# Routing three groups of three blocks, reading the table's columns in five parts, and normalising the second batch on ScalarE

## The chip, the cores and the metric

One core of one Trainium2 chip. The time is the device time of one execution of the whole kernel in microseconds; the figure compared is the median of several executions.

## What is computed

A decoder layer over 4 x 512 tokens of 512 elements, in float32, in three stages, each with its own layer normalisation and residual:

```python
x = x + hgrn_attention(layernorm(x))          # stage 1: gates, a scan along the sequence, rms, Wo
x = x + token_experts(layernorm(x), ids)      # stage 2: 4 experts, chosen by token id; silu(x W) * (x W) W
x = x + moe(layernorm(x))                     # stage 3: 8 experts, the 2 best by gate product, gelu, biases
# stage 3
gate_score, gate_idx = top_k(softmax(x @ gate_w), 2)
combine = sum over k of gate_score / sum * onehot(gate_idx) * alpha
out = sum over experts of combine * (gelu(x @ fc1[e] + b1[e]) @ fc2[e] + b2[e])
```

## The kernel before

Every engine runs its own program in order; semaphores join them. Products are made of three float16 or float32r matmuls of 512 columns (high and low halves; lines 691 to 695), so a block of 128 rows by one 512 x 512 matrix is twelve matmuls.

**Stage 1** goes by batch b of four and, in a batch, by units e of four. In batch 0 VectorE also routes stage 2 (place2, slots2, onehots2, experts_of_blocks2, token_rows2) and normalises the rows of batch 1 in place (norm, line 1215): tile 0 in beside_sigmoid, tiles 1 and 2 in beside_square, tile 3 in beside_projection of unit 2, before low_raw(3). TensorE turns the normalised rows in between(1), after all units of batch 0, and then needs row2_done from token_rows2 (line 785).

**Stage 2** works on NB2 = 19 blocks j of 128 rows, sorted by expert. A block's rows are gathered by GpSimd (gather2, three blocks ahead), turned, multiplied (z2), passed through silu, turned again, multiplied (out2), added to the residual (x2 on VectorE) and normalised (root3 on GpSimd, the normalisation on ScalarE, line 1163), stored to x3_rows by SyncE and scattered to the output by GpSimd (scatter_x2, line 576, each waiting for the one before to land). Three blocks later TensorE turns the normalised rows (turn_x3) and makes the eight gate logits (logits2). On ScalarE the loop body's order is silu, x_T copy (turn_in2), the high half of a stage 3 matrix (high_weights), x_norm_T copy (turn_x3), hidden_T copy, normalisation.

**Routing of stage 3** goes along in groups of blocks, GROUPS: first_choice, second_choice, places and shares on VectorE in four consecutive blocks, ranks3 on TensorE and second_exp on GpSimd between them. With a group's places and shares known, GpSimd scatters its rows, number and share, into a table in DRAM (place, line 594; one indirect transfer for each block and choice; PLACES2 and PLACES3 give the turns: loop index: (group, first, count)). EARLY = 9 blocks, the first groups, fill the first EARLY3 = 11 blocks of stage 3 (early_list), so that these can start before the last blocks of stage 2 are routed; late_list makes the list of the other 28.

**Stage 3** works on NB3 = 39 blocks. SyncE reads each block's column of the table (read_columns, one small transfer for each block) in parts given by COLUMNS; every part has one semaphore, and gather3 of a part's first block on GpSimd waits for the whole of it. Parts 0 and 1 are read in SyncE's turns 16 and 17 of stage 2, once all early scatters have landed; part 2 after all late ones and late_list, in turn j = EARLY3 - 2 of the loop that also loads the biases; part 3 behind that loop. TensorE's order in block j is z3(j), logits2 of the last blocks, ranks3, turn_in3(j + 1), and out3(j - 1) with turn_hidden3(j) put in after its first chunk of three matmuls (expert3, `between`). VectorE turns the products into hidden (hidden3) and y rows (biased_y3); routing pieces stand behind biased_y3. GpSimd adds y rows to the output (add3).

## Time and profile before

| | |
|---|---|
| median of 3 runs | 692.79 us (691.54 to 695.92) |
| profiled execution: its time | 693.04 us |
| its span | 691.3 us, mean granted clock 0.948 |
| TensorE matmuls busy | 597.3 us (86% of the span) |
| VectorE, ScalarE, GpSimd busy | 439.6, 336.5, 247.8 us |

Times in the rows are microseconds from the start of the span. A wait is idle time of an engine and what ended it. A timeline row gives start, duration, engine, line, operation, output <- inputs and, in brackets, the idle time before it and its releaser. Line numbers are those of the kernel before.

### The profile page before, as it was taken

The numbers are of one execution on the slowest core, as the hardware profiler recorded it, in microseconds if no ns is written. First come the engines' busy times: TensorE is split into PE (matmuls) and PEld (weight loads), VectorE is DVE, ScalarE is ACT, GpSimd is POOL, SyncE is SP. The second block draws the span as 40 slices with busy tenths as digits, with TensorE's granted clock in tenths as the row PEclk, the third lists the DMA queues.
The fourth block names the chain that finished last, engine by engine and source line by source line (L and its number), as shares of the span: only waits on it lengthen the run. The fifth ranks groups of instructions, "written<-read, shape, count | busy, mean of one in ns | idle before, by whom it ended". The sixth has DMA issues, their size and how long they took to land.

```text
span 691.3 us, 10490 instructions
## 1 busy us (share of the span) xinstructions
PE 597.3 (86%) x3071; PEld 380.2 (55%) x3071; DVE 439.6 (64%) x855; ACT 336.5 (49%) x539; POOL 247.8 (36%) x253
## 2 busy tenths in 40 slices
PE   2986998998998999999798589779499999999980
PEld 2764876876876655555455345434255555555540
DVE  6788588788698576677577535655056555555540
ACT  3635666666563276666565333334144444444430
POOL 2011111111113144435658465554334344443421
PEclk9999999999899899999899979999699999999995
DMA  8863644854113857788987167644544444444532
GB/s 301 312 236 123 241 163 174 295 203 141 64 61 120 286 188 232 256 259 249 199 205 202 54 155 122 148 95 74 105 81 92 92 92 82 84 85 88 93 46 30
DMA packets 57077, 105.91 MB, mean 153 GB/s; under 512 B 11968, under 2 KB 12096, under 8 KB 57024
## 3 DMA queue, kind: packets, MB, share of 16 engines
q1 hardware_dynamic: 35424, 55.10, 26.0%
q0 software_dynamic: 14208, 35.46, 23.7%
q10 hardware_dynamic: 7392, 14.68, 5.8%
q8 instruction: 29, 0.48, 0.3%
q14 instruction: 24, 0.20, 0.1%
HBM read 75.60 MB, written 29.62 MB: 152 GB/s over the span
## 4 chain that ended last, share of the span: by engine, by line
PE 43%; DVE 19%; DMA 16%; issue 9%; ACT 5%; POOL 4%; SPq 2%; DVEq 0%; POOLq 0%; ACTq 0%
DMA out_rows<-x_rows,row_of_slot 13%; PE bank L693 12%; PE bank L694 12%; PE bank L695 12%; PE bank L850 5%; DVE scan_state L1245 3%; DVE scan_state L1248 2%; DVE scan_input L1239 2%; DVE scan_state L1252 2%; DVE scan_input L1236 2%; DVE mixed_T L1255 2%; ACT sigmoid_o L1064 1%; DMA slots_dram<-slot_row_of_choice,place_of_choice 1%; POOL x_rows L560 1%; DMA x_rows<-x_rows_dram,slot_row_of_block 1%
## 5 line engine op out<-in xcount | busy, mean ns | idle before, releaser
L649 POOL DMA_INDIRECT out_rows<-y_rows,slot_row_of_block x39 | 61.8, 1585 | 122.9 <-PE bank L850 75.0
L1824 DVE SCALAR_TENSOR_TENSOR hidden_T<-hidden,scales_i,hidden_T 128x512 f16<-128x512 f32 x39 | 29.3, 751 | 93.9 <-ACT hidden_T L1188 93.9
L693 PE MATMUL bank<-x_norm_T,attn_w 128*128 128x512 f32 x192 | 76.7, 399 | 7.1 <-ACT g_squared L1072 4.5
L694 PE MATMUL bank<-x_norm_T,attn_w 128*128 128x512 f32 x192 | 75.6, 394 | 0.0
L695 PE MATMUL bank<-x_norm_T,attn_w 128*128 128x512 f32 x192 | 75.4, 393 | 0.0
L1129 ACT ACTIVATE x_T<-bank 128x512 f16<-128x512 f32 x39 | 23.3, 597 | 103.1 <-PE bank L850 103.1
L1182 ACT ACTIVATE hidden<-bank,fc_bias_of_block,undo 128x128 f32<-128x128 f32 x156 | 58.6, 456 | 29.5 <-PE bank L850 29.5
L693 PE MATMUL bank<-expert_w,hidden_T 128*128 x156 | 60.6, 388 | 2.5 <-DVE y_rows L1817 2.5
L695 PE MATMUL bank<-expert_w,hidden_T 128*128 x156 | 60.7, 389 | 0.0
L693 PE MATMUL bank<-expert_w,x_T 128*128 x156 | 60.0, 385 | 0.7 <-DVE x_T L1612 0.7
L694 PE MATMUL bank<-expert_w,hidden_T 128*128 x156 | 60.5, 388 | 0.0
L694 PE MATMUL bank<-expert_w,x_T 128*128 x156 | 59.9, 384 | 0.0
L695 PE MATMUL bank<-expert_w,x_T 128*128 x156 | 59.6, 382 | 0.0
L546 POOL TENSOR_TENSOR ctx_stage<-ctx_stage,g_squared 128x512 f32<-128x512 f32 x12 | 15.9, 1323 | 114.3 <-ACT g_squared L1072 114.3
L640 POOL DMA_INDIRECT x_rows<-x_rows_dram,slot_row_of_block x39 | 38.8, 994 | 30.3 <-DMA slot_row_of_block<-slots_dram 19.2
L1612 DVE SCALAR_TENSOR_TENSOR x_T<-bank,x_T 128x512 f16<-128x512 f32 x39 | 27.0, 691 | 32.9 <-ACT x_T L1129 32.9
L693 PEld LDWEIGHTS bank<-x_norm_T,attn_w 128*128 128x128 f32 x192 | 36.6, 191 | 17.6 <-ACT g_squared L1072 6.9
L594 POOL DMA_INDIRECT slots_dram<-slot_row_of_choice,place_of_choice x38 | 39.4, 1037 | 13.6 <-issue 13.3
L695 PEld LDWEIGHTS bank<-x_norm_T,attn_w 128*128 128x128 f32 x192 | 36.5, 190 | 7.8
L694 PEld LDWEIGHTS bank<-x_norm_T,attn_w 128*128 128x128 f32 x192 | 36.5, 190 | 7.2
L850 PE MATMUL bank<-ident,x_rows 128*128 128x128 f32 x156 | 24.6, 282 | 18.0 <-DMA x_rows<-x_rows_dram,slot_row_of_block 18.0
L1188 ACT ACTIVATE hidden_T<-hidden,scales_i 128x512 f16<-128x512 f32 x39 | 28.1, 722 | 22.0 <-PE bank L695 21.9
(278 smaller groups left out, 1390.2 us busy)
## 6 DMA issues: line engine op xcount, KB each, us to landing
to_measure<-in_expert_w ACTq DMA_DIRECT2D x14, 1024.0 KB, 5.3
raw<-in_expert_w SPq DMA_DIRECT2D x10, 1024.0 KB, 9.3
x_rows_dram<-x_norm SPq DMA_DIRECT2D x27, 256.0 KB, 2.3
ctx_stage<-in_expert_w SPq DMA_DIRECT2D x6, 1024.0 KB, 10.2
attn_raw<-in_ctxT SPq DMA_DIRECT2D x4, 1024.0 KB, 13.0
x_residual<-in_x SPq DMA_DIRECT2D x16, 256.0 KB, 4.4
x_rows_dram<-x_residual SPq DMA_DIRECT2D x16, 256.0 KB, 4.3
x_norm<-in_x SPq DMA_DIRECT2D x3, 1024.0 KB, 6.4
```

Source lines behind the costliest of these rows:

```text
L594: pool.indirect_dma_start(out=table, out_offset=bass.IndirectOffsetOnAxis(ap=place_i[:, k, t:t + 1], axis=0), in_=vals[:, k, t, :], in_off ...
L640: pool.indirect_dma_start(out=xg[j % 4][:, :], out_offset=None, in_=rows, in_offset=bass.IndirectOffsetOnAxis(ap=cols[:, j, 0:1], axis=0), ...
L649: pool.indirect_dma_start(out=out, out_offset=bass.IndirectOffsetOnAxis(ap=cols[:, j, 1:2], axis=0), in_=yb[:, j % 2, :], in_offset=None, ...
L693: pe.matmul(dst, lhs_lo, rhs[0], start=(n == 0), stop=False)
L694: pe.matmul(dst, lhs_hi, rhs[0], start=False, stop=False)
L695: return pe.matmul(dst, lhs_hi, rhs[1], start=False, stop=last)
L850: last = pe.transpose(dst[:, c * P:(c + 1) * P], src[:, c * P:(c + 1) * P], ident[:, :])
L1129: act.activation(xgT[:, 0, :], ps_xt[:, :], ACT.Copy, scale=X_SCALE).then_inc(xgT_hi, 1)
L1182: act.activation(hg[:, part], ps_ht[:, part], ACT.Gelu, bias=b1j[:, j % 2, c:c + 1], scale=undo[:, 0:1]).then_inc(hg_done, 1)
L1188: act.activation(hgT[:, 0, :], hg[:, :], ACT.Copy, scale=h_scale).then_inc(hgT_hi, 1)
L1612: dve.scalar_tensor_tensor(xgT[:, 1, :], ps_xt[:, :], X_SCALE, xgT[:, 0, :], ALU.mult, ALU.subtract).then_inc(xgT_lo, 1)
L1824: dve.scalar_tensor_tensor(hgT[:, 1, :], hg[:, :], h_scale, hgT[:, 0, :], ALU.mult, ALU.subtract).then_inc(hgT_lo, 1)
```

## The change

- The nine early blocks are routed in three groups of three and no longer in groups of five and four. GROUPS has five groups, EARLY_GROUPS = 3 of them early; the turns of VectorE (shares ahead of first_choice), TensorE (ranks3), second_exp and place on GpSimd follow. early_list moves from block 14 to 15. Early table scatters stand in GpSimd's turns 8, 9, 11, 12, 14 and 15, three each, where they stood in 10 to 16 with 3, 3, 2, 2, 3, 4 and 1.
- COLUMNS goes from parts of 5, 6, 8 and 20 columns to 2, 9, 3, 5 and 20; part 3 is read in turn EARLY3 - 1 of SyncE's loop.
- The gate product of the last block (logits2(18)) is made at the end of block 1 of stage 3 and not in block 2; turn_x3(18) moves to block 0. first_choice, second_choice, places, shares and late_list of the last group, ranks3, its exponential and its scatters all come one block sooner. places and shares share one block as before.
- out3 puts turn_hidden3 in after the second chunk (at=2) and not after the first.
- ScalarE in stage 2 copies x_norm_T (turn_x3) ahead of x_T and the weights; in stage 3 it copies x_T ahead of the last x_norm_T.
- The rows of batch 1 are normalised by ScalarE (norm_next: Identity with scale rstd and bias -mean * rstd, two tiles in unit 2, two in unit 3) and no longer by VectorE. VectorE makes -mean, GpSimd the product.
- ranks2 shares rank_done, so the counts of places are one higher.

```diff
-GROUPS = ((0, 5), (5, 4), (9, 5), (14, 5))
+GROUPS = ((0, 3), (3, 3), (6, 3), (9, 5), (14, 5))
+EARLY_GROUPS = 3
-COLUMNS = (0, 5, EARLY3, EARLY3 + 8, NB3)
+COLUMNS = (0, 2, EARLY3, EARLY3 + 3, EARLY3 + 8, NB3)
@@ sync
+                if j == EARLY3 - 1:
+                    read_columns(3)
                 early_bias(j)
                 if j < 2 + E3:
                     all_biases((j - 2,))
-            read_columns(3)
+            read_columns(4)
@@ gpsimd
                 if b == 0:
                     root1(1)
+                    pool.wait_ge(rstd1, 2)
+                    pool.tensor_tensor(shift[:, :], rstd[:, :], minus_mean[:, :], ALU.mult).then_inc(rstd1, 1)
-            PLACES2 = {10: (0, 0, 3), 11: (0, 3, 3), 12: (0, 6, 2), 13: (0, 8, 2), 14: (1, 0, 3), 15: (1, 3, 4), 16: (1, 7, 1), 19: (2, 0, 4)}
-            PLACES3 = {0: (2, 4, 3), 1: (2, 7, 3), 5: (3, 0, 3), 6: (3, 3, 3), 7: (3, 6, 4)}
-            EXPS2 = {9: 0, 13: 1, 18: 2}
+            PLACES2 = {8: (0, 0, 3), 9: (0, 3, 3), 11: (1, 0, 3), 12: (1, 3, 3), 14: (2, 0, 3), 15: (2, 3, 3), 19: (3, 0, 4)}
+            PLACES3 = {0: (3, 4, 3), 1: (3, 7, 3), 4: (4, 0, 4), 5: (4, 4, 3), 6: (4, 7, 3)}
+            EXPS2 = {7: 0, 10: 1, 13: 2, 18: 3}
@@ tensor, stage 2 and 3
-                if j in (9, 13, 18):
-                    ranks3((9, 13, 18).index(j))
+                if j in (7, 10, 13, 18):
+                    ranks3((7, 10, 13, 18).index(j))
-                expert3(ps_o, hgT, E3, experts3[j], between).then_inc(y3_done, 1)
+                expert3(ps_o, hgT, E3, experts3[j], between, 2).then_inc(y3_done, 1)
-                if j == 1:
-                    turn_x3(NB2 - 1)
-                if j < 3:
+                if j < 2:
                     logits2(NB2 - 3 + j)
-                if j == 4:
-                    ranks3(3)
+                if j == 3:
+                    ranks3(4)
                 if j + 1 < NB3:
                     turn_in3(j + 1)
                 if j == 0:
                     turn_hidden3(0)
+                    turn_x3(NB2 - 1)
                 else:
                     out3(j - 1, lambda: turn_hidden3(j) if j < NB3 else None)
+                if j == 1:
+                    logits2(NB2 - 1)
@@ scalar
+            def norm_next(tiles):
+
+                act.wait_ge(rstd1, 3)
+                for t in tiles:
+                    act.activation(xn[:, t, :], xn[:, t, :], ACT.Identity, bias=shift[:, t:t + 1],
+                                   scale=rstd[:, t:t + 1]).then_inc(x_normed, 1)
+                    if u in (2, 3):
+                        norm_next((2 * u - 4, 2 * u - 3))
+                if j >= 3:
+                    turn_x3(j - 3)
                 if j + 1 < NB2:
                     turn_in2(j + 1)
                 if 2 <= j < 2 * E3:
                     high_weights(j - 2)
-                if j >= 3:
-                    turn_x3(j - 3)
@@ vector, stage 1, 2 and 3
-                    if e == 2:
-                        norm(1, (0,))
-                    if e == 2:
-                        norm(1, (1, 2))
                     if e == 2:
-                        norm(1, (3,))
                         low_raw(3)
-                if j in (7, 11, 16):
-                    first_choice((7, 11, 16).index(j))
-                if j in (8, 12, 17):
-                    second_choice((8, 12, 17).index(j))
-                if j in (9, 13, 18):
-                    places((9, 13, 18).index(j))
-                if j in (10, 14, 19):
-                    shares((10, 14, 19).index(j))
-                if j == 14:
+                if j in (8, 11, 14, 19):
+                    shares((8, 11, 14, 19).index(j))
+                if j in (5, 8, 11, 16):
+                    first_choice((5, 8, 11, 16).index(j))
+                if j in (6, 9, 12, 17):
+                    second_choice((6, 9, 12, 17).index(j))
+                if j in (7, 10, 13, 18):
+                    places((7, 10, 13, 18).index(j))
+                if j == 15:
                     early_list()
@@ stage 3
+                if j == 1:
+                    first_choice(4)
                 if j == 2:
-                    first_choice(3)
+                    second_choice(4)
                 if j == 3:
-                    second_choice(3)
+                    places(4)
+                    shares(4)
                 if j == 4:
-                    places(3)
-                    shares(3)
-                if j == 5:
                     late_list()
```

## Rows read from the trace of the kernel before

**Rows 1.** The page's chain that ended last: shares of the span by line.
```profile
DMA out_rows<-x_rows,row_of_slot 13%; PE bank L693 12%; PE bank L694 12%; PE bank L695 12%; PE bank L850 5%; DVE scan_state L1245 3%; DVE scan_state L1248 2%; DVE scan_input L1239 2%; DVE scan_state L1252 2%; DVE scan_input L1236 2%; DVE mixed_T L1255 2%; ACT sigmoid_o L1064 1%; DMA slots_dram<-slot_row_of_choice,place_of_choice 1%; POOL x_rows L560 1%; DMA x_rows<-x_rows_dram,slot_row_of_block 1%
```

**Rows 2.** TensorE's list of waits: us in total, times, longest.
```profile
PE bank L850 <- DVE hidden_pre L1810: 7.4, 4, 3.6
PE bank L871 <- ACT x_norm_T L1134: 5.1, 11, 0.5
```

**Rows 3.** TensorE's timeline at four waits.
```profile
66.42 0.80 PE L693 MATMUL bank<-attn_w,mixed_T 128*128 128x512 f32 x1 [3.23 <-DVE row_of_slot L1513]
...
340.48 1.04 PE L858 MATMUL bank<-ident_f,x_rows 128*128 128x128 f16 x8 [3.76 <-DMA x_rows<-x_rows_dram,row_of_slot]
...
398.60 1.11 PE L850 MATMUL bank<-ident,x_rows 128*128 128x128 f32 x4 [7.16 <-DMA x_rows<-x_rows_dram,slot_row_of_block]
...
494.03 1.11 PE L850 MATMUL bank<-ident,x_rows 128*128 128x128 f32 x4 [10.88 <-DMA x_rows<-x_rows_dram,slot_row_of_block]
```

**Rows 4.** Windows: length, busy PE, PEld, DVE, ACT, POOL, clock, DMA share, GB/s.
```profile
316.35:324.39 8.04, 7.58 (x48) 4.56 (x48) 6.35 (x15) 5.28 (x7) 4.24 (x4) 1.00 0.85 267
...
333.34:347.64 14.30, 10.54 (x57) 5.71 (x57) 6.46 (x17) 5.51 (x7) 9.64 (x11) 0.76 0.96 223
...
398.60:404.94 6.34, 6.34 (x21) 3.06 (x21) 0.93 (x2) 1.41 (x2) 2.93 (x5) 0.55 0.60 197
404.94:420.22 15.28, 13.68 (x74) 7.82 (x72) 6.68 (x19) 7.88 (x15) 10.63 (x12) 0.89 0.64 122
...
434.33:442.51 8.18, 6.45 (x41) 3.37 (x39) 5.12 (x15) 2.82 (x6) 4.39 (x4) 1.00 0.59 136
442.51:450.63 8.12, 6.27 (x33) 3.20 (x32) 4.98 (x16) 2.82 (x6) 3.63 (x3) 1.00 0.65 153
450.63:462.08 11.45, 7.80 (x34) 3.57 (x33) 6.61 (x19) 2.82 (x6) 7.57 (x7) 0.86 0.49 120
...
480.40:500.44 20.04, 9.16 (x34) 4.51 (x33) 3.36 (x6) 2.82 (x6) 6.14 (x5) 0.66 0.42 85
500.44:506.49 6.05, 6.05 (x33) 3.22 (x32) 3.42 (x6) 2.82 (x6) 1.97 (x3) 1.00 0.47 77
```

**Rows 5.** Timelines of GpSimd and SyncE around the first wait.
```profile
376.55 0.97 POOL L594 DMA_INDIRECT slots_dram<-slot_row_of_choice,place_of_choice  x1 [0.30 <-issue]
...
383.35 1.01 POOL L594 DMA_INDIRECT slots_dram<-slot_row_of_choice,place_of_choice  x1 [0.60 <-issue]
...
395.21 1.03 POOL L640 DMA_INDIRECT x_rows<-x_rows_dram,slot_row_of_block  x1 [5.33 <-DMA slot_row_of_block<-slots_dram]
...
400.24 1.00 POOL L576 DMA_INDIRECT out_rows<-x_rows,row_of_slot  x1 [0.30 <-issue]
...
388.28 4.79 SPq L454 DMA_DIRECT2D slot_row_of_block<-slots_dram  x5
...
394.29 5.83 SPq L454 DMA_DIRECT2D slot_row_of_block<-slots_dram  x6
```

**Rows 6.** Timelines of GpSimd and SyncE around the second wait.
```profile
472.93 0.96 POOL L594 DMA_INDIRECT slots_dram<-slot_row_of_choice,place_of_choice  x1 [0.30 <-issue]
...
489.62 1.00 POOL L640 DMA_INDIRECT x_rows<-x_rows_dram,slot_row_of_block  x1 [13.82 <-DMA slot_row_of_block<-slots_dram]
...
479.45 8.03 SPq L454 DMA_DIRECT2D slot_row_of_block<-slots_dram  x8
```

**Rows 7.** Timelines of VectorE and ScalarE in batch 0.
```profile
57.23 0.54 DVE L1218 TENSOR_SCALAR x_norm<-x_norm,mean_var,rstd 128x512 f32<-128x512 f32 x1
...
63.65 0.63 ACT L1064 ACTIVATE sigmoid_o<-scan_state 128x512 f32<-128x512 f32 x1 [4.46 <-DVE scan_state L1245]
```

**Rows 8.** Two lines' instructions: duration ns min/median/max, first and last start.
```profile
L1163 ACT ACTIVATE x_norm<-x_rows,minus_mean_rstd,rstd x19: 802/815/823, 253.4 to 409.1; 128x512 f32<-128x512 f32 x19
...
L567 POOL TENSOR_TENSOR rstd<-var_eps,minus_half x19: 570/586/2343, 250.7 to 407.4; 128x1 f32<-128x1 f32 x19
```

**Rows 9.** VectorE groups, 292 to 382: busy us, mean ns | idle before.
```profile
L1643 DVE TENSOR_REDUCE expert_of_choice<-eighths_of_candidates 128x5 f32<-128x40 f16 (+1 forms) x5 | 1.0, 193 | 0.2
```

More of the change, by code:

```diff
@@ L138, in decoder_layer @@
     rstd = at(d, "rstd", [P, TB], f32)
+    minus_mean = at(r2, "minus_mean", [P, TB], f32)
+    shift = at(r2, "minus_mean_rstd", [P, TB], f32)
     bnx = at(d, "bn_stats_x1", [P, TB, 6], f32)
@@ L799, in ranks2 @@
                 pe.matmul(ps_route[:, 0:n], before[:, :], both, start=True, stop=True)
-                pe.matmul(ps_route[:, n:2 * n], ones_b[:, :], both, start=True, stop=True).then_inc(rank2_done, 1)
+                pe.matmul(ps_route[:, n:2 * n], ones_b[:, :], both, start=True, stop=True).then_inc(rank_done, 1)
             def ranks3(g):
@@ L928, in _, with expert3 @@
                     logits2(j - 3)
-            def expert3(dst, left, first_matrix, e, between=None):
+            def expert3(dst, left, first_matrix, e, between=None, at=1):
                 for c in range(C):
-                    if c == 1 and between:
+                    if c == at and between:
                         between()
```

26 lines of the change are left out of this document (14 added, 12 removed).

## The prediction

> **What bounds the kernel now.** I read the page's chain of work first [rows 1]: TensorE's matmuls are its largest part, but one transfer stands beside them with 13%, the scatter of the second stage's rows (out_rows from x_rows, line 576). It belongs to a loop on GpSimd in which each scatter waits for the last one. TensorE's list of waits comes next [rows 2]: 7.4 us in four for VectorE's hidden_pre copy, 5.1 us in eleven of at most 0.5 us for ScalarE's x_norm_T copy (line 1134). Its timeline [rows 3] shows what outweighs both: 18.0 us in two waits for gathered x3 rows, 7.16 and 10.88. The first stands at 391.4 to 398.60; the windows [rows 4] put the second at 480.40 to 500.44: 20.04 us for one block of the third stage that takes 6.05 us undisturbed, at a granted clock of 0.66. An idle stretch is thus paid twice: after the first one the clock is 0.55 from 398.60 to 404.94.
>
> The timelines of GpSimd and SyncE tell what is late. At the first wait [rows 5] GpSimd issues block 15's table scatters (the third at 376.55), then one left over at 383.35; SyncE's five column reads start 4.9 us later, at 388.28, and take 4.79 us; the first gather leaves at 395.21, its rows are there 3.4 us later. At the second [rows 6] the last scatter is issued at 472.93, SyncE starts 6.5 us later and needs 8.03 us for eight reads, and gather 11, which needs all eight, leaves at 489.62, 2.1 us after them.
>
> **The change part by part, on the profiled execution's own 693.0 us (span 691.3); the median of the three runs is 692.8.**
>
> *Second wait.* Last group's routing comes one block sooner (its VectorE list now sits in block 4 and not 5, its scatters end in GpSimd turn 6 and not 7) and part 2 is three columns and not eight. I rebuild the times below from z3(0), the first product of the third stage, at 401.8 (next part), in z3-to-z3 steps.
> z3(0) to z3(2): clean work is 24 matmuls of expert_w for z3(0) and z3(1) (5.2), 12 for out3(0) (2.6), five groups of transposes (2.2), three logits (2.4): 12.4; plus 2.6 for z3(0) at the low clock level and 1.0 of small waits: 16.0, to 417.8 (before: 420.22).
> z3(2): no logits, no routing that reaches TensorE, 6.05, to 423.9. z3(3): ranks and the second choice, as 434.33 to 442.51 before, 8.2, to 432.1. z3(4) and z3(5): as 442.51 and 450.63 before (8.12 and 11.45) less 0.65 each, since turn_hidden3 now stands behind six matmuls and not three (0.22 each, 6.05 us being 24 of them and eight transposes), so hidden_pre has that much longer: 7.5 and 10.8, to 450.4. Then five blocks of 6.05 to 6.2: z3(10) at 474.8.
> Before, the last scatter stood 10.85 us after z3(7) (462.08, where the row of the list's block ends [rows 4, 6]). Now it is 450.4 + 10.85, less 1.3 for one scatter fewer in the turn (0.96 and 0.30 idle): 460.0. SyncE 6.5 later: 466.5; three reads 3.0; 2.1 to the gather: 471.6; 4.4 to landing (489.62 to the end of the wait at 494.03): 476.0. TensorE asks for it 2.75 after z3(10): 477.5. So the stall goes by a margin of 1.5 us only, and z3(11) stands at 480.8 instead of 500.44. Behind gather 11 on GpSimd stands add3(7), not yet ready then. Five later columns (part 3) are read behind early_bias(9); gather 14 is three blocks off. In sum from z3(0) to z3(11): 95.5 before, 79.0 now, -16.5.
>
> *First wait.* Block 15's turn has three scatters and none is left for turn 16, so the last early one is at 376.5. SyncE 6.5 later (the longer of the two lags): 383.0; two reads 2.0; 2.1: gather 0 may go at 387.1. GpSimd comes to it after root 16, two scatters (2.6) sooner than before: 387.3. Landing 390.7, against 398.60, so 7.9 sooner. But gather 2, which was in part 0, now waits for part 1, nine reads: 385.0, 1.2 for the store between, 8.8, 2.1: 397.1, where TensorE has finished block 18 long ago. Behind gather 2 on GpSimd are scatter 17 and root 17 [rows 5] (400.24 before, now 398.4), which x3(17) on ScalarE and turn_x3(17) on TensorE wait for. So z3(0) moves only by those 1.8 us, and by 1.3, an estimate, that TensorE came late to turn_x3(17) before because block 18's second product ran at the low clock: 401.8 for 404.94, **-3.1**. The new idle stretch of some 4 to 6 us before it is why I charged z3(0) at the low level above.
>
> *at=2 in the undisturbed blocks:* nothing. They take 6.05 us [rows 4], TensorE's own time, and hidden_pre costs no time there; the hidden chain starts 0.65 us later with about 1 us to spare. Without that cover it would cost up to 0.65 x 28 = 18 us.
>
> *The second batch's normalisation.* On VectorE three of the four tiles stand where it would otherwise wait for ScalarE's sigmoid or copy; only the last, 0.54 us at 57.23 [rows 7], stands on the path to row_of_slot, for which TensorE waits 3.23 us until 66.42 [rows 3]: **-0.5**. ScalarE pays 4 x 0.8 us (0.815, a normalisation by Identity in the second stage [rows 8]); it idles 4.46 us before 63.65 [rows 7], from 59.2 on, so the last two tiles are there at 60.8 and TensorE's turns, which waited for VectorE until 60.0, slip by about 0.8, inside the 3.2. If that cover failed, +1. The new minus_mean and the product on GpSimd are of 4 columns and stand beside other waits: nothing.
>
> *Second stage.* A fifth group adds 23 VectorE instructions of about 0.2 us [rows 9] (5 us over four blocks; VectorE's blocks there have about that to spare in all), one exponential and one ranks product. ScalarE copies x_norm_T before x_T and the weights: up to -5.1. The stall before 340.48 [rows 3] (window of 14.30 us against 8.0 of a block without it, clock 0.76 [rows 4]) may go with the scatters spread more evenly: -6.3, or recur. Against both stands the scatter loop of [rows 1]: it sets when x3 comes. So between -11 and +6; I take **-1**, near zero, because the loop is what the chain shows.
> GpSimd's root takes 0.586 us and at most 2.343 [rows 8]; at the end of the stage it took the long time. The Trainium skill, SBUF — State Buffer, section Who interferes with whom, says that VectorE and GpSimd share a port pair as an exclusive lock, so the loser waits for the whole instruction; the trace agrees in kind, the long ones lie beside VectorE's splits of the weights. By it, a shifted phase at root 16 would give 1.8 us back, 670 in place of 672.
>
> Sum: -3.1 - 16.5 - 0.5 - 1 = -21.1; 693.0 - 21.1 = 671.9. **Forecast 672.**
>
> **Rivals.**
> 1. The second stage runs freer too: the 5.1 and the 6.3 are gained. 661. For it: VectorE and ScalarE have time there. Against: the scatter loop. Range 656 to 667, chance 0.17.
> 2. The columns of part 2 come late all the same (margin 1.5 us; SyncE is in order, and a scatter took 6.5 us to be seen): then the second stall comes back wholly or in part. Wholly, 672 + 14 = 686. For it: every step above is a lag borrowed from another place of the trace. Chance 0.14, mostly at 679 to 686.
> 3. The change does not do what it says at the first wait: the nine reads hold gather 2 so long that z3(0) is no earlier, and the clock stays low for z3(1) as well: +3.1 + 2.6, 678. It lies in the forecast's range.
> 4. Slower: the early table scatters fill the software queue in six blocks (8, 9, 11, 12, 14, 15), and in each the row gather lands late as it did at 340.48, 3.76 us and 2.5 of slow clock. Six are 38 us, less the 6.3 there already: 672 + 31 = 703. It decides from five of the six blocks on (31.5 - 6.3 = 25 us eats the 21.1). Against: in seven scatter turns before, this happened once. Chance 0.04.
>
> **The numbers.** Forecast (667 to 679) 0.62, rival 1 0.17, rival 2 0.14, rival 4 0.04, the rest unnamed. The range for 8 in 10 reaches into rivals 1 and 2: 661 to 683. What this kernel's measurement can tell from no change is about 1%, that is 686 to 700: faster 0.88 (forecast, rival 1, most of 2), same 0.08, slower 0.04.
>
> **What would show it.** Right: no idle of TensorE above 2 us at the eleventh block of the third stage, with the clock at 1.00; gather 0 some 7 us and z3(0) only some 3 us sooner; a wait of turn_x3(17) for ScalarE's x_norm; logits of the second stage without the 0.46 us; TensorE resuming at 65.9 in batch 1. Wrong: blocks of the second stage at 8.0 us no shorter but several with a gather wait; undisturbed third-stage blocks over 6.05 us (then at=2 costs); a wait of several us before block 11.

## The result and the profile after

The changed kernel took 671.61 us (median of 4 runs, 669.94 to 672.39), the kernel before beside it 692.16 (690.06 to 695.92): a ratio of 0.971, 95% interval 0.968 to 0.974, or 20.6 us less. The forecast was 672. Of seven executions of the kernel before beside the first experiments one, of 702.02 us, was in the chip's slower state and is left out below. A right total can be made of wrong terms, so the rest of this text is about the terms. Two of them turned out badly sized.

The page's chain of the changed kernel still has the scatter of the second stage's rows beside the matmuls; it is 10% of the chain now, not 13% [rows 1]:

```profile
PE bank L700 12%; PE bank L701 12%; PE bank L702 12%; DMA out_rows<-x_rows,row_of_slot 10%; PE bank L857 5%; DMA out_rows<-y_rows,slot_row_of_block 3%; DVE scan_state L1264 3%; DMA slots_dram<-slot_row_of_choice,place_of_choice 2%; DVE scan_state L1267 2%; DVE scan_input L1258 2%; DVE scan_state L1271 2%; DVE scan_input L1255 2%; ACT sigmoid_o L1081 2%; POOL x_rows L565 1%; DVE mixed_T L1274 1%
```

TensorE's list of waits after the change (us in total, times, longest), against [rows 2]:

```profile
PE bank L865 <- DMA x_rows<-x_rows_dram,row_of_slot: 9.6, 4, 4.7
...
PE bank L857 <- ACT x_norm L1180: 6.5, 3, 5.4
PE bank L857 <- DVE hidden_pre L1824: 4.5, 2, 3.1
PE bank L857 <- DMA x_rows<-x_rows_dram,slot_row_of_block: 3.3, 2, 1.7
```

The eleven waits of the logits for x_norm_T are gone (5.1 us before), and the two big waits for gathered x3 rows have shrunk from 18.0 us to 3.3. Two things are new: a wait of 5.4 us for ScalarE's x_norm, and more time lost to the gathers of the second stage's rows (9.6 us in four, before 6.1 us in three). TensorE's timeline has them one by one, against [rows 3]:

```profile
65.56 0.66 PE L700 MATMUL bank<-attn_w,mixed_T 128*128 128x512 f32 x1 [2.06 <-DVE row_of_slot L1527]
...
318.68 0.39 PE L865 MATMUL bank<-ident_f,x_rows 128*128 128x128 f16 x2 [4.67 <-DMA x_rows<-x_rows_dram,row_of_slot]
...
387.16 0.48 PE L857 MATMUL bank<-ident,x_rows 128*128 128x128 f32 x1 [1.71 <-DMA x_rows<-x_rows_dram,slot_row_of_block]
...
397.17 0.48 PE L857 MATMUL bank<-ident,x_norm 128*128 128x128 f32 x1 [5.38 <-ACT x_norm L1180]
...
473.42 0.33 PE L857 MATMUL bank<-ident,x_rows 128*128 128x128 f32 x1 [1.59 <-DMA x_rows<-x_rows_dram,slot_row_of_block]
```

Windows of the changed kernel, against [rows 4] (length; busy time of PE, PEld, DVE, ACT, POOL; granted clock; DMA share; GB/s). They are an undisturbed block of the second stage and one with a late gather, then z3(0), z3(5), z3(10) and z3(11) of the third stage:

```profile
288.13:295.44 7.31, 7.31 (x50) 4.55 (x50) 5.57 (x12) 5.21 (x7) 5.73 (x5) 1.00 0.78 261
310.82:324.45 13.63, 8.96 (x50) 5.16 (x50) 5.92 (x12) 5.51 (x7) 9.75 (x11) 0.87 1.04 231
398.08:405.45 7.37, 6.21 (x34) 3.62 (x32) 1.65 (x4) 2.63 (x4) 5.70 (x7) 0.85 0.51 166
435.48:444.86 9.38, 6.27 (x33) 3.21 (x32) 6.63 (x19) 2.82 (x8) 7.25 (x8) 1.00 0.69 140
469.08:476.94 7.86, 6.27 (x34) 3.21 (x33) 3.36 (x6) 2.83 (x8) 3.56 (x3) 1.00 0.71 158
476.94:482.99 6.05, 6.05 (x34) 3.28 (x32) 3.36 (x6) 2.82 (x8) 3.10 (x3) 1.00 0.67 127
```

The second stage's block fell from 8.04 us to 7.31, all of which TensorE is now busy. The block that took 20.04 us before takes 7.86, at full clock. GpSimd and SyncE around the two waits, against [rows 5, 6] (start, duration, instruction, idle time before it and releaser):

```profile
372.49 0.97 POOL L599 DMA_INDIRECT slots_dram<-slot_row_of_choice,place_of_choice  x1 [0.31 <-issue]
...
378.76 0.36 SPq L457 DMA_DIRECT2D slot_row_of_block<-slots_dram  x1
...
382.42 2.35 POOL L647 DMA_INDIRECT x_rows<-x_rows_dram,slot_row_of_block  x1 [0.76 <-issue]
...
393.07 1.01 POOL L647 DMA_INDIRECT x_rows<-x_rows_dram,slot_row_of_block  x1 [5.80 <-DMA x_rows_dram<-x_norm]
394.38 1.00 POOL L581 DMA_INDIRECT out_rows<-x_rows,row_of_slot  x1 [0.30 <-issue]
...
455.29 0.96 POOL L599 DMA_INDIRECT slots_dram<-slot_row_of_choice,place_of_choice  x1 [0.30 <-issue]
...
463.30 2.54 SPq L457 DMA_DIRECT2D slot_row_of_block<-slots_dram  x3
...
470.12 0.99 POOL L647 DMA_INDIRECT x_rows<-x_rows_dram,slot_row_of_block  x1 [4.35 <-DMA slot_row_of_block<-slots_dram]
```

Gather 0 leaves 12.8 us sooner (382.42 for 395.21). Gather 2 (393.07) comes only after the nine reads of part 1, and behind it stand scatter 17 and the root that block 17's norm needs. The row puts its wait down to a store; by the code it waits for the stores of the nine early blocks, long done, and for the nine reads, the last of which SyncE issued at 390.54.

I cut each profiled execution at four instants that every trace has: the first product of the second stage z2(0), its last z2(18), and the third stage's z3(0) and z3(11). The table is worked out from the timelines; the last column is the span less z3(11). "Changed, 2nd" and "3rd" are further executions of the same kernel on other chips. Each row is a single execution, and the three of the changed kernel differ by up to 4.0 us in a column.

| kernel | to z2(0) | to z2(18) | to z3(0) | to z3(11) | rest |
|---|---|---|---|---|---|
| before | 235.7 | 145.3 | 24.0 | 95.5 | 190.9 |
| changed | 234.0 | 142.4 | 21.7 | 78.9 | 191.3 |
| changed, 2nd | 230.0 | 145.3 | 21.6 | 81.4 | 191.3 |
| changed, 3rd | 230.6 | 142.5 | 22.4 | 81.2 | 191.1 |
| last group as before | 230.4 | 150.0 | 18.2 | 90.0 | 190.8 |
| part 2 of eight columns | 231.6 | 148.1 | 20.4 | 87.2 | 191.1 |
| two early groups | 230.1 | 142.5 | 23.4 | 78.1 | 190.7 |
| first part of five columns | 232.9 | 143.0 | 19.7 | 81.5 | 190.9 |
| two groups and five columns | 234.1 | 141.8 | 22.8 | 80.6 | 190.8 |
| ScalarE's order as before | 234.8 | 145.2 | 20.6 | 81.0 | 190.7 |
| turn of hidden as before | 230.2 | 141.1 | 21.9 | 80.3 | 190.8 |
| norm on VectorE | 234.9 | 141.8 | 21.2 | 81.0 | 191.0 |
| first part of three columns | 234.7 | 145.4 | 17.2 | 81.9 | 191.2 |
| three columns, scatters later | 234.5 | 142.3 | 16.1 | 80.1 | 192.7 |

Behind z3(11) nothing changed but in the last kernel, which loses 1.5 us there. The largest step by far is z3(0) to z3(11).

### The profile page after: what moved, and what is told of

Its sections match the earlier page's. It is cut to its first block, busy times and chain, and to the rows that moved or that the text cites. A ratio compares the mean times of both kernels' runs of the same rounds, so it can differ in the third digit from the quotient of the medians.

```text
span 668.2 us, 10530 instructions
## 1 busy us (share of the span) xinstructions
PE 589.4 (88%) x3073; PEld 379.4 (57%) x3073; DVE 443.1 (66%) x875; ACT 339.5 (51%) x543; POOL 256.3 (38%) x255
## 4 chain that ended last, share of the span: by engine, by line
PE 42%; DVE 17%; DMA 16%; issue 8%; POOL 7%; ACT 6%; SPq 2%; POOLq 0%; DVEq 0%; ACTq 0%
PE bank L700 12%; PE bank L701 12%; PE bank L702 12%; DMA out_rows<-x_rows,row_of_slot 10%; PE bank L857 5%; DMA out_rows<-y_rows,slot_row_of_block 3%; DVE scan_state L1264 3%; DMA slots_dram<-slot_row_of_choice,place_of_choice 2%; DVE scan_state L1267 2%; DVE scan_input L1258 2%; DVE scan_state L1271 2%; DVE scan_input L1255 2%; ACT sigmoid_o L1081 2%; POOL x_rows L565 1%; DVE mixed_T L1274 1%
## 5 line engine op out<-in xcount | busy, mean ns | idle before, releaser
L700 PE MATMUL bank<-expert_w,hidden_T 128*128 x156 | 59.7, 383 | 2.8 <-DVE y_rows L1831 2.7
L702 PE MATMUL bank<-expert_w,hidden_T 128*128 x156 | 59.9, 384 | 0.0
L701 PE MATMUL bank<-expert_w,hidden_T 128*128 x156 | 59.8, 384 | 0.0
L647 POOL DMA_INDIRECT x_rows<-x_rows_dram,slot_row_of_block x39 | 40.9, 1049 | 21.9 <-issue 11.7
L599 POOL DMA_INDIRECT slots_dram<-slot_row_of_choice,place_of_choice x38 | 41.1, 1081 | 14.0 <-issue 13.1
L565 POOL DMA_INDIRECT x_rows<-x_rows_dram,row_of_slot x19 | 22.4, 1180 | 32.3 <-DVE x_rows L1603 20.1
L581 POOL DMA_INDIRECT out_rows<-x_rows,row_of_slot x19 | 24.6, 1296 | 20.8 <-issue 18.1
```

The costliest lines, as they stand in the source:

```text
L565: pool.indirect_dma_start(out=x1g[:, j % 4, :], out_offset=None, in_=rows, in_offset=bass.IndirectOffsetOnAxis(ap=row2[:, j:j + 1], axis=0 ...
L581: pool.indirect_dma_start(out=out, out_offset=bass.IndirectOffsetOnAxis(ap=row2[:, j:j + 1], axis=0), in_=x2b[:, j % 2, :], in_offset=None ...
L599: pool.indirect_dma_start(out=table, out_offset=bass.IndirectOffsetOnAxis(ap=place_i[:, k, t:t + 1], axis=0), in_=vals[:, k, t, :], in_off ...
L647: pool.indirect_dma_start(out=xg[j % 4][:, :], out_offset=None, in_=rows, in_offset=bass.IndirectOffsetOnAxis(ap=cols[:, j, 0:1], axis=0), ...
L700: pe.matmul(dst, lhs_lo, rhs[0], start=(n == 0), stop=False)
L701: pe.matmul(dst, lhs_hi, rhs[0], start=False, stop=False)
```

## The experiments

**The second wait: does it need both edits?** My theory was that the margin of 1.5 us for gather 11 is made of both, so that either alone leaves a stall. The first kernel is the changed one again, as the standard of this comparison; beside it the kernel before took 696.76 us (median of six, 691.25 to 700.20), a wide spread.

> The changed kernel once more, beside the others on the same chip. Every theory: 670 to 672 us, ratio to the kernel before 0.97. It is the base that the other runs are read against.

Measured: 673.97 us (671.33 to 676.83), ratio 0.968 (0.961 to 0.974). The last scatter starts at 457.22, SyncE reads 8.3 us later, and z3(11) comes at 478.35 with no wait at all; in the first execution there was one of 1.59 us. So the margin is near zero, and its sign differs by execution.

```diff
-            PLACES3 = {0: (3, 4, 3), 1: (3, 7, 3), 4: (4, 0, 4), 5: (4, 4, 3), 6: (4, 7, 3)}
+            PLACES3 = {0: (3, 4, 3), 1: (3, 7, 3), 5: (4, 0, 3), 6: (4, 3, 3), 7: (4, 6, 4)}
(ranks3(4) and second_exp(4) in turn 4, logits2(18), first_choice, second_choice,
 places, shares and late_list of the last group each one block later)
```

> The changed kernel, but the last group's gate product, choices, places, list, exponential and scatters one block later, as before; part 2 still has three columns. My theory (the second wait needs both the earlier scatters and the shorter part): the last scatter comes 6.5 us later against TensorE's blocks, the wait before block 11 of stage 3 grows from 1.6 to about 8 us and the clock falls once: +9 us, about 680. Rival (the three-column part alone removes the wait): within 2 us of the changed kernel.

Measured: 680.65 us (679.97 to 685.12), ratio 0.979 (0.972 to 0.985); 6.7 us over the changed kernel beside it. Its last scatter, its three column reads, gather 11 and TensorE's wait:

```profile
466.85 0.96 POOL L599 DMA_INDIRECT slots_dram<-slot_row_of_choice,place_of_choice  x1 [0.30 <-issue]
...
473.90 2.54 SPq L457 DMA_DIRECT2D slot_row_of_block<-slots_dram  x3
...
478.56 0.99 POOL L647 DMA_INDIRECT x_rows<-x_rows_dram,slot_row_of_block  x1 [8.83 <-DVE y_rows L1832]
...
482.50 0.48 PE L857 MATMUL bank<-ident,x_rows 128*128 128x128 f32 x1 [5.13 <-DMA x_rows<-x_rows_dram,slot_row_of_block]
```

The window of the waiting block and of the one behind it:

```profile
474.61:488.62 14.01, 8.88 (x34) 0.76 0.57 119
488.62:494.67 6.05, 6.05 (x34) 1.00 0.45 80
```

Of 14.01 us, 6.05 are the block, 5.13 the wait, and 2.8 the granted clock, 0.76 after the wait. From z3(0) to z3(11) it takes 90.0 us, 8.6 to 11.2 more than the changed kernel's three executions. The wait came out shorter than the 8 us expected, the loss of 6.7 us smaller than the 9.

```diff
-COLUMNS = (0, 2, EARLY3, EARLY3 + 3, EARLY3 + 8, NB3)
+COLUMNS = (0, 2, EARLY3, EARLY3 + 8, NB3)
(SyncE reads the last part, of twenty columns, behind its loop, as before)
```

> The changed kernel, but part 2 holds eight columns again and part 3 twenty; the last group stays one block sooner. My theory: gather 11 waits for five more reads of about 1 us, so the wait before block 11 grows from 1.6 to 6 or 7 us and the clock falls: +7 us, about 678. Rival A (the earlier scatters alone remove the wait): within 1.5 us. Rival B (the software queue's backlog and not SyncE's reads sets when the columns land): within 1.5 us too, with the last read's landing late by itself.

Measured: 680.35 us (678.54 to 681.06), ratio 0.976 (0.970 to 0.982); 6.4 us over its neighbour. All eight columns have to land before gather 11:

```profile
459.94 0.96 POOL L597 DMA_INDIRECT slots_dram<-slot_row_of_choice,place_of_choice  x1 [0.30 <-issue]
...
466.94 8.59 SPq L457 DMA_DIRECT2D slot_row_of_block<-slots_dram  x8
...
477.67 0.99 POOL L645 DMA_INDIRECT x_rows<-x_rows_dram,slot_row_of_block  x1 [6.84 <-DMA slot_row_of_block<-slots_dram]
...
482.17 0.33 PE L855 MATMUL bank<-ident,x_rows 128*128 128x128 f32 x1 [3.81 <-DMA x_rows<-x_rows_dram,slot_row_of_block]
```

From z3(0) to z3(11) it takes 87.2 us, 5.8 to 8.3 more than the changed kernel. The wait of 3.81 us is again shorter than expected (6 or 7), the loss in time about as expected (7). With either edit undone the wait comes back, so both were needed, and the prediction's mechanism of this wait stands.

**The first wait: what limits z3(0)?** The prediction said gather 2, held by nine reads. Then three columns in the first part should free it.

```diff
-COLUMNS = (0, 2, EARLY3, EARLY3 + 3, EARLY3 + 8, NB3)
+COLUMNS = (0, 3, EARLY3, EARLY3 + 3, EARLY3 + 8, NB3)
```

> The changed kernel with one column moved from part 1 to part 0 (3, 8, 3, 5, 20), so that gather 2 no longer waits for part 1. My theory (in the changed kernel gather 2 holds scatter 17 and root 17 behind nine reads, and TensorE's 5.4 us wait for x_norm is that): gather 2 leaves at about 387.6 and not 393.1, z3(0) starts 5 to 6 us sooner, and a shorter idle stretch gives back some slow clock: -6 to -8 us, 663 to 665. Rival (x3 of block 17 waits for scatter 16 to land or for VectorE, and the wait only changes its name): 0 to -2 us.

Measured: 670.87 us (667.88 to 676.96), ratio 0.964 (0.957 to 0.972), 3.1 under the changed kernel beside it, less than I expected. The cause I named was right: gather 2 waits 0.19 us where it waited 5.80, and z3(0) stands 21.4 us behind the start of the last early scatter, in the changed kernel 25.6, 25.8 and 25.7. But 4.9 us were lost again soon after: z3(2) to z3(3) took 10.95 us and not 6.05. Part of that is made good by other blocks, which ran faster than in the changed kernel's execution on the same chip (z3(0) to z3(1) 6.29 us and not 8.58), so that z3(0) to z3(11) is longer by only 0.5 us (81.9 for 81.4). GpSimd's timeline of this kernel, from the gather 2 that is now free to gather 3 at 406.30, and TensorE's wait for gather 3's rows:

```profile
391.34 1.01 POOL L647 DMA_INDIRECT x_rows<-x_rows_dram,slot_row_of_block  x1 [0.19 <-issue]
...
401.18 1.03 POOL L599 DMA_INDIRECT slots_dram<-slot_row_of_choice,place_of_choice  x1 [0.60 <-issue]
402.51 0.96 POOL L599 DMA_INDIRECT slots_dram<-slot_row_of_choice,place_of_choice  x1 [0.30 <-issue]
403.77 0.96 POOL L599 DMA_INDIRECT slots_dram<-slot_row_of_choice,place_of_choice  x1 [0.30 <-issue]
405.03 0.96 POOL L599 DMA_INDIRECT slots_dram<-slot_row_of_choice,place_of_choice  x1 [0.30 <-issue]
406.30 0.99 POOL L647 DMA_INDIRECT x_rows<-x_rows_dram,slot_row_of_block  x1 [0.31 <-issue]
...
417.60 0.48 PE L857 MATMUL bank<-ident,x_rows 128*128 128x128 f32 x1 [3.33 <-DMA x_rows<-x_rows_dram,slot_row_of_block]
```

Gather 3 occupies GpSimd for 0.99 us, and its rows are there 11.3 us after its issue, as the list of transfers says (us to landing):

```profile
x_rows<-x_rows_dram,slot_row_of_block POOLq DMA_INDIRECT x1, 11.3
```

In the changed kernel the first three gathers of that kind, with no table scatter just ahead of them, landed after 4.7, 3.5 and 3.4 us (the last at 393.07). The Trainium skill, Perfetto Trace Analysis, section DMA Instruction — SWDGE (GPSIMD), says that such an instruction's shown end is the end of making descriptors, not of the transfer; the trace agrees, 0.99 us shown and 11.3 to landing.

**The two edits at the first wait, undone.** First the groups (GROUPS and EARLY_GROUPS as before, with the turns of before up to the end of the second stage):

```diff
-GROUPS = ((0, 3), (3, 3), (6, 3), (9, 5), (14, 5))
-EARLY_GROUPS = 3
+GROUPS = ((0, 5), (5, 4), (9, 5), (14, 5))
+EARLY_GROUPS = 2
```

> The early nine blocks are routed in two groups (five and four blocks) as before; everything else stays as in the changed kernel: five parts of the columns, the last group a block sooner, the second batch normalised by ScalarE. In the profile of the changed kernel the last early scatter starts at 372.49 us and z3(0) at 398.08, 25.6 us later; in its second execution the distance is 25.8, with the last scatter 1.4 us sooner. In the kernel before, the last early scatter stands some 4.7 us later against the blocks of the second stage. Theory A (three groups serve the first wait alone): z3(0) comes 3.5 to 5 us later after z2(18), nothing changes from z3(0) to z3(11) (79 to 82 us), the time is 675 to 677. Rival B (three groups cost the second stage what they gain at its end: the waits of TensorE for the gathers of the roots were 9.6 us in 4 and 11.2 us in 5 in two executions of the changed kernel, 6.1 us in 3 before): z2(0) to z2(18) shrinks by 3 us or more against 142.4 and 145.3, the gather waits are back near 6 us, and the time is within 1 us of the changed kernel (670 to 673).

Measured: 671.92 us (666.48 to 676.43), ratio 0.975 (0.970 to 0.979) against 690.15 for the kernel before beside it. The last early scatter does stand 3.2 to 4 us later against z2(18), as theory A says, but z3(0) only 1.0 to 1.8 us later. But z2(0) to z2(18) did not get shorter (142.5 us, in the changed kernel 142.4, 145.3 and 142.5), as rival B wanted, and only the gather waits are lower as it says (7.3 us in 3):

```profile
PE bank L865 <- DMA x_rows<-x_rows_dram,row_of_slot: 7.3, 3, 4.3
```

From z2(0) to z3(0) it takes 165.9 us, in the changed kernel 164.1, 166.9 and 164.9. So with a first part of two columns the three groups move time about, and what they gain is under what executions differ by. The ratios (0.975 against 0.971, 0.968 and 0.971) overlap too.

Then the columns, and both together, with the changed kernel for a third time on the same chip:

> The changed kernel once more, as the standard for the three kernels beside it: 669 to 672 us. In its profile z2(0) stands either at 230 to 231.6 us or at 233.9 to 234.8, by where TensorE's half clock falls around 62 us (in the idle wait or after it); z3(0) comes 25.6 to 25.8 us after the start of the last early scatter.

Measured: 670.13 us (668.68 to 673.04), ratio 0.971 (0.967 to 0.975).

```diff
-COLUMNS = (0, 2, EARLY3, EARLY3 + 3, EARLY3 + 8, NB3)
+COLUMNS = (0, 5, EARLY3, EARLY3 + 3, EARLY3 + 8, NB3)
```

> Only the first part of the columns is undone: it reads five blocks again before SyncE goes on to the next six; the three early groups stay. Theory A (z3(0) waits for gather 2, and so for all early columns, which are read just as soon either way; the small first part serves only gathers 0 and 1, and brings next to nothing by itself): gathers 0 and 1 issue 3 to 4 us later, z3(0) stays 25 to 26.5 us behind the last early scatter or comes up to 1 us sooner, since gather 2 then waits for five columns alone, and the time is within 1.5 us of the changed kernel. Rival B (the prediction's first term: the small first part brings its share of 3 us): z3(0) 2.5 us or more later against the last early scatter, time 673 to 674.

Measured: 668.64 us (663.18 to 671.88), ratio 0.966 (0.962 to 0.971): 1.5 us less than with the small first part, if anything. Gather 0 leaves at 386.01 and waits 4.15 us for its five columns, but gather 2 follows at 389.72 without a wait. That is 17.1 us behind the last early scatter (372.65), where in the changed kernel it was 20.6 (393.07 from 372.49) and 20.7 in its third execution:

```profile
386.01 1.04 POOL L647 DMA_INDIRECT x_rows<-x_rows_dram,slot_row_of_block  x1 [4.15 <-DMA slot_row_of_block<-slots_dram]
...
389.72 1.01 POOL L647 DMA_INDIRECT x_rows<-x_rows_dram,slot_row_of_block  x1 [0.18 <-issue]
```

z3(0) is 22.9 us behind the last early scatter, not 25.7. The first part of two columns is thus a loss of 2.9 us there, more than theory A allowed for (up to 1): it serves gathers 0 and 1 and puts gather 2 behind nine reads.

> Both edits meant for the first wait are undone, two early groups of five and four blocks and a first part of five columns; the last group's earlier schedule, its own part of the columns, the later turn, the new order and the norm stay. Theory A (these two edits together are worth little; two groups alone cost nothing in the run before this one, since their gather waits of 7.3 us stood against 9.6 to 14.4 with three groups): z2(0) to z3(0) takes 165 to 168 us against 163.0 to 166.9 in four executions with three groups, time within 2 us of the changed kernel. Rival B (each alone is covered by the other, together they bring the predicted 3 us or more): z2(0) to z3(0) 168 to 171 us, time 673 to 676.

(The diff is that of the two kernels above together.) Measured: 670.72 us (667.54 to 673.04), ratio 0.970 (0.966 to 0.974), and 670.13 for the changed kernel beside it. z2(0) to z3(0) takes 164.6 us. All that was done for the first wait shows 0.6 us of the time, which is below what can be told: the two intervals, each some 2.7 us to either side, don't exclude a gain of 2 or 3 us, but the time and the cut are theory A's. The table's cuts suggest that this is a gain and a loss together. With five columns in the first part three groups took 19.7 us from z2(18) to z3(0) and two groups 22.8, at 668.64 and 670.72 us in all; two columns instead of five (21.7, 21.6 and 22.4) then gave most of that back. Single executions and overlapping intervals can't settle differences of 2 us.

**The second stage's order, the turn of hidden, the norm.** Each undone alone:

```diff
+                    (u_order: ScalarE, second stage)
-                if j >= 3:
-                    turn_x3(j - 3)
                 if j + 1 < NB2:
                     turn_in2(j + 1)
                 if 2 <= j < 2 * E3:
                     high_weights(j - 2)
+                if j >= 3:
+                    turn_x3(j - 3)
```

> ScalarE's order in the second stage is that of before: the copies of x_T and the high weights come first, then the norm of the block two back. Theory A (the order is only a consequence of the new logits' place; the scatters and gathers of the roots set the second stage's pace): within 2 us of the changed kernel, the 7.3 us blocks of the second stage stay at 7.3. Rival B (the order carries the second stage's 0.7 us per block, as the kernel before had 8.04 us where the changed one has 7.31): the undisturbed blocks go back towards 8.04, ten of them, so 3 to 7 us slower, 675 to 679, with a short wait of TensorE for x_norm or x_norm_T in each.

Measured: 672.99 us (670.99 to 676.58), ratio 0.976 (0.973 to 0.979), with 0.972 (0.969 to 0.975) for the kernel beside it that differs from the changed one only in the turn of hidden. TensorE's list of waits has x_norm_T back:

```profile
PE bank L865 <- DMA x_rows<-x_rows_dram,row_of_slot: 7.2, 3, 2.7
PE bank L878 <- ACT x_norm_T L1151: 5.6, 12, 0.5
```

and an undisturbed block takes 8.04 us again:

```profile
265.93:273.97 8.04, 7.58 (x50) 4.58 (x49) 5.26 (x9) 5.28 (x7) 2.79 (x4) 1.00 0.70 220
```

So rival B is right on the mechanism: the order alone is worth the 0.73 us a block. But of the sum only 2 to 3 us show in the time, and the intervals touch. With the blocks slower TensorE waits less for the gathers (7.2 us in 3, against 9.6, 11.2 and 8.9). That fits theory A, by which a faster block loses part of its gain again at the next gather; no run tests it by itself.

```diff
-                expert3(ps_o, hgT, E3, experts3[j], between, 2).then_inc(y3_done, 1)
+                expert3(ps_o, hgT, E3, experts3[j], between).then_inc(y3_done, 1)
```

> The turn of hidden stands after the first chunk of an expert's second product again, not after the second. Theory A (as in the prediction: it matters only where the GELU is late): blocks 5 to 10 of the third stage stay at 6.05 us; the waits of TensorE for hidden_pre in z3(4) and z3(5), 1.39 and 3.11 us in the changed kernel, grow by 0.65 each; the time is 1 to 1.5 us longer. Rival B (the later turn costs something downstream that is hidden in these waits): no difference or a gain, up to 1 us.

Measured: 669.94 us (666.04 to 672.38), ratio 0.972 (0.969 to 0.975). Undisturbed blocks take 6.05 to 6.06 us either way. The waits for hidden_pre in z3(4) and z3(5) are longer than the changed kernel's (1.39, 1.20 and 1.23; 3.11, 3.11 and 3.12), by 0.3 to 0.65 us:

```profile
428.61 0.33 PE L857 MATMUL bank<-ident,hidden_pre 128*128 128x128 f32 x1 [1.85 <-DVE hidden_pre L1824]
...
438.29 0.33 PE L857 MATMUL bank<-ident,hidden_pre 128*128 128x128 f32 x1 [3.41 <-DVE hidden_pre L1824]
```

The later turn shortens these two waits, and less than 1 us can't be told in the time (ratio 0.972 without it, 0.968 to 0.971 with it).

```diff
-                    if u in (2, 3):
-                        norm_next((2 * u - 4, 2 * u - 3))
(VectorE: norm(1, (0,)), norm(1, (1, 2)) and norm(1, (3,)) as before)
```

> VectorE normalises the second batch again, as in the kernel before. Theory A: TensorE resumes in the second batch 0.5 to 0.9 us later (66.4 instead of 65.6 us), and the time grows by as much. Rival B (most of the 4 to 5 us by which the first stage's end moves between executions of one kernel hides it): TensorE resumes later, but the first stage's end, between 230.0 and 234.7 us in five executions of kernels with this part of the code in common, shows nothing of it, and the time is within 0.5 us.

Measured: 672.61 us (669.58 to 675.89), ratio 0.976 (0.972 to 0.979), 2.7 us over its neighbour (0.972). TensorE resumes at 66.45 us, after 3.23 us of waiting, as before the change [rows 3]:

```profile
66.45 0.71 PE L700 MATMUL bank<-attn_w,mixed_T 128*128 128x512 f32 x1 [3.23 <-DVE row_of_slot L1530]
```

Against the changed kernel's first execution that is 0.9 us (66.45 for 65.56), as theory A says. Over all traces TensorE resumes at 66.42 and 66.45 with VectorE's norm, and between 64.8 and 66.0 in the twelve with ScalarE's, so the gain there is 0.4 to 1.7 us. What more there is may lie in the clock (last section); two executions with VectorE's norm are too few to tell.

**A kernel from what was learned.** Three columns in the first part, and the ten scatters of the fourth group behind gathers 4, 5 and 6 (the expectation says 3, 4 and 5), so that gather 3 isn't queued behind four of them:

```diff
-COLUMNS = (0, 2, EARLY3, EARLY3 + 3, EARLY3 + 8, NB3)
+COLUMNS = (0, 3, EARLY3, EARLY3 + 3, EARLY3 + 8, NB3)
-            PLACES2 = {..., 15: (2, 3, 3), 19: (3, 0, 4)}
-            PLACES3 = {0: (3, 4, 3), 1: (3, 7, 3), 4: (4, 0, 4), ...}
+            PLACES2 = {..., 15: (2, 3, 3)}
+            PLACES3 = {1: (3, 0, 4), 2: (3, 4, 3), 3: (3, 7, 3), 4: (4, 0, 4), ...}
```

> The first part of the columns serves three blocks, and in addition the ten scatters of the fourth group's table entries move behind gathers 3, 4 and 5, a block later each. With three columns alone z3(0) came 21.4 us after the last early scatter instead of 25.6, but z3(2) to z3(3) took 10.95 us instead of 6.05, since gather 3 stood behind four scatters (issued at 406.30, landed 11 us later). Theory A (that is where the gain went): z3(2) to z3(3) falls to 6.1 to 7.5 us, z3(0) to z3(11) comes to 77 to 79 us, and the time is 664 to 667. Rival B (the wait only moves on, to the ranks of the last group or to hidden_pre in z3(4) and z3(5), which stand on VectorE's chain and not on the gathers): z3(2) to z3(3) falls, z3(0) to z3(11) stays at 81 to 82, time 668 to 670.

Measured: 666.96 us (664.75 to 669.17), ratio 0.965 (0.961 to 0.968); 3.2 us under the changed kernel on the same chip. Gather 3 leaves at 395.99 and lands 4.1 us after its issue:

```profile
x_rows<-x_rows_dram,slot_row_of_block POOLq DMA_INDIRECT x1, 4.1
```

z3(2) to z3(3) is back at 6.05 us and z3(0) at 20.3 us behind the last early scatter, with no wait over 2 us around it. From z3(0) to z3(11) it takes 80.1 us, between the two theories; the ranks (1.92 us) and hidden_pre (1.39 and 3.05) take their waits as before, which is rival B's part. The time lies in theory A's range, but against the neighbour on the same chip it is no better than three columns alone were (3.2 us under it, and 3.1; ratios 0.965 and 0.964). What was gained at z3(2), 4.9 us, was largely lost later: from z3(9) to z3(14) five blocks take 6.84, 7.59, 6.83, 6.56 and 6.62 us where 6.05 is undisturbed, in all 4.2 us over (with three columns alone 1.0), with a wait for gathered rows in each, the longest of them this:

```profile
469.36 0.66 PE L857 MATMUL bank<-ident,x_rows 128*128 128x128 f32 x4 [1.31 <-DMA x_rows<-x_rows_dram,slot_row_of_block]
```

So both kernels with three columns stand some 3 us under the changed one, and moving the scatters is not shown to be worth anything in the time. That the moved scatters cause these later waits is not shown either.

## Why the prediction was right, and where it wasn't

**Second wait, -16.5: right, a little large.** Foretold was 79.0 us from z3(0) to z3(11). The changed kernel took 78.9, 81.4 and 81.2, so -14.1 to -16.6. Inside, terms were off that happened to cancel. SyncE started its reads 8.0, 8.3 and 7.8 us behind the last scatter's start, not 6.5; the last scatter came 57.2, 60.3 and 60.1 us behind z3(0), for 58.2 forecast. In the first execution 6.8 us went by from the start of the reads to gather 11's issue (463.30 to 470.12) and not 5.1, and TensorE was at z3(10) 71.0 us after z3(0), 2.0 sooner than forecast: the margin of 1.5 us was used up and the wait was 1.59, with no low clock behind it. In the other two the reads took 4.7 and 5.1 us as forecast, z3(10) came only after 75.4 and 75.2 us, and nothing waited. So the blocks and the chain of scatter and reads decide the margin together, and that it held within 1.6 us is partly luck. That the stall goes needed both edits, as two runs showed.

**First wait, -3.1: the figure was met, the reason given for it fell.** z2(18) to z3(0) took 2.3 us less, in the other executions 2.4 and 1.6. I saw that nine reads would hold gather 2, and that is what happened: gather 0 much sooner, then the 5.38 us wait of turn_x3(17) for x_norm. But I took the rest of the 3.1 from the two table scatters moved away and from the clock, as gains of these edits. With both undone the time is the same (670.72 beside 670.13). The mistake was to compare with the kernel before, not with the kernel that has all the other edits. In that one, five columns in the first part reach gather 2 sooner than two and nine. The smaller first part helped its own consumers, gathers 0 and 1, only; here the last of the three set the end. That the figure of -3.1 was nearly met is luck. Where the 2.3 us come from is open: the stretch from z2(0) to z3(0) took 169.2 us before and 162.7 to 168.5 in the eight kernels that undo one of the edits, or both of the first wait's, and no run undoes them all.

**Second stage, -1: the term that was mis-sized.** I put the reordering of ScalarE's copies, the gather stall and VectorE's additional work into one range of -11 to +6 and took a value near zero, since the scatter loop binds. The runs take it apart. The order takes 0.73 us off each undisturbed block, and undoing it costs 2 to 3 us of time. The stage's own length came to -2.8, 0.0 and -2.8 us. The gather waits rose from 6.1 us in 3 to between 8.9 and 11.2 in 4 or 5. In the first execution all four gathers waited for stand right behind three table scatters; the one at 307.36 landed 11.3 us after issue and TensorE waited 4.67 us for it. In the kernel before, too, all three stood behind two or three scatters (waits of 3.76, 0.98 and 1.33 us), where the prediction counted one stall in seven turns. That is the mechanism of rival 4, at a tenth to a sixth of its price (2.8 to 5.1 us more of waits, against 31) and never near its point of decision.

The rule of the Trainium skill that the prediction cites (SBUF — State Buffer, Who interferes with whom: a long root when VectorE holds the shared pair) did not decide anything. Root 16 was short in the changed kernel (0.57 us, begun 0.7 us ahead of VectorE's split of 2.34) and long in its second execution (2.46 us, begun 0.3 us into it), which agrees with the rule, and z3(0) stood 25.6 and 25.8 us behind the last early scatter in the two: gather 2 covers it. The forecast without the rule's 1.8 us was the right one.

**Norm, -0.5: about that or somewhat more.** By TensorE's resuming 0.4 to 1.7 us; undone, the time rose by 2.7 us against a neighbour whose interval touches its own.

**The turn of hidden: nothing in undisturbed blocks, as said,** 6.05 us in each. The 1.3 us for the two delayed blocks is 0.8 to 1.0 in the traces (the two waits of the kernel with the earlier turn against the three executions of the changed kernel).

**What was to show it.** All five signs came, two of them larger than foretold: no idle stretch over 2 us at block 11 with the clock at 1.00, gather 0 far sooner (12.8 us, foretold some 7) and z3(0) less so (6.9 us, foretold some 3, of which 4.6 were there at z2(18) already), the wait for x_norm, no wait of the logits, and TensorE resuming at 65.56. One of the signs against came in part: several waits for gathers in the second stage, though its blocks did get shorter. The sum came out right because -1 and -0.5 were too small by about as much as had to be taken from the first wait's -3.1: undoing both of its edits left 670.72 and so nearly the whole gain. That these errors cancel is luck. No run has the second wait's two edits alone, so how the rest divides is known only from the cuts and from single edits undone.

## What to carry to other kernels

When a transfer is split so that a first consumer can start, look up which consumer ends the wait: against a first part of five columns, one of two brought gather 0 forward by 3.4 us (9.9 behind the last early scatter, not 13.4) and put z3(0) back by 2.9, because gather 2 was the one that mattered. A gather behind scatters in the same software queue is late by more than its issue shows (11.3 against 4.1 us to landing), so look where moving them puts the delay: here moving the scatters behind gather 4 freed gather 3, and later blocks lost much of what that gave. Weigh each edit against the kernel with all the others: two edits that each look good against the old kernel may be worth nothing beside the rest.

## What the runs showed of the hardware

**TensorE's low clock falls in different places in executions of one program.** The first stage ended (z2(0)) at 230.0 to 231.6 us in six executions with ScalarE's norm, at 232.9 in one and at 234.0 to 234.8 in five; the code that runs up to there is the same in all twelve, and each chip used for the comparisons had executions of both kinds. Two windows of the changed kernel, first execution:

```profile
65.50:69.50 4.00, 3.94 (x12) 0.57 0.24 90
224.00:230.00 6.00, 6.00 (x15) 0.53 0.77 284
```

and the same windows in its third:

```profile
65.50:69.50 4.00, 4.00 (x25) 1.00 0.14 52
224.00:230.00 6.00, 6.00 (x30) 0.89 1.04 372
```

Columns are length, PE busy, granted clock, DMA share and GB/s. TensorE idled about 2.1 us just ahead of the first window in both executions (waits of 2.06 and 2.07 us for row_of_slot), and then worked at 1.2 GHz level most of the window in one and at 2.4 in the other. The second window, behind a wait of 3.6 us for ctx_stage, shows the same, though less than it seems: the wait ends 2 us sooner in the third execution, and over the 8 us from its end the clock is 0.57 in one and 0.79 in the other. Up to 4.8 us of the difference between single executions arise in this stage, which is as much as any edit but the second wait's was worth; why the clock falls where it does is not shown here; only medians over several executions, or the cuts of the table above, can tell edits of this size.

**A gather lands late behind table scatters, and beside SyncE's weights too.** In the first execution of the changed kernel the second stage's gathers landed 4.1 to 4.3 us after issue before SyncE loads weights (237.53 to 252.31). With weights under way and no table scatter in the 8 us ahead of them seven gathers (259.04 to 324.99) took 7.1 to 9.0 us, and the five right behind three scatters 7.7 to 11.3. Two of these, at 288.64 without scatters and at 307.36 behind them:

```profile
x_rows<-x_rows_dram,row_of_slot POOLq DMA_INDIRECT x1, 9.0
...
x_rows<-x_rows_dram,row_of_slot POOLq DMA_INDIRECT x1, 11.3
```

So in that stage the scatters account for only part of a landing of 11 us; in addition their own issues, three of 1.3 us each, hold the gather back before it leaves. Gather 3 of the third stage, 11.3 and 4.1 us in the two kernels above, left within 3 us behind transfers of SyncE's in both. No run moves SyncE's loads and leaves the scatters, so the shares of the two are not separated.

**Table scatters are seen late.** From the start of the last one to SyncE's first read behind it 6.3 us passed at the first wait and 8.0 at the second in the changed kernel; over all executions it was 4.4 to 8.2 us at the first and 6.5 to 8.9 at the second. The chain of scatter, three reads, gather 11 and its rows took 20.9 to 22.9 us from the last scatter to z3(11) in all twelve executions with a part of three columns, and 27.4 and 27.5 us in the two with a part of eight.
